# Around a mixture-of-experts stage: bias tables cleared by DMA, biases over 64 partitions, routing work moved in the order

## The diff under test

- `bt` (three buffers) is no longer cleared by GpSimd but by three DMAs that read zeros from DRAM, issued in the last batch's attention.
- The biases are split over 64 partitions of 320 numbers instead of 8 partitions of 2560. `bt` has the layout of eight blocks of 160, and the bias matmuls read it with a stride.
- The choices and gates (`R`, `G`) of layer 1 are made for batches 0 to 4 near the start of the last batch's attention, and their running counts (`PS`, 0) as well; batches 5 to 7 follow at the end. Before it was 0 to 5 at unit 9 of the last batch.
- ScalarE takes the gates' exponential at `G` instead of `R`.
- At the end of the attention the transposes `LX` of batch 6 come before `O3` of batch 7.
- The gates `G` come before the first table, and the second table comes behind tile 0's first products. `lane` and `gate_parts` get memory of their own.
- Two weight splits of the first mixture (`V` 2 and 3) move out of the attention into steps 0 and 2 of the first mixture; the others come at other units.

```diff
-            if layer == 0 and b == 6 and u == 11:
-                order.append(("V", 0))
             if layer == 0 and b == 7:
-                order += {3: [("V", 1)], 6: [("V", 2)], 9: [("V", 3)]}.get(u, [])
-            if layer == 0 and b == 6 and u == 9:
-                order += [("R", 0, 0), ("G", 0, 0)]
-            if layer == 1 and b == 7 and u == 9:
-                order += [("R", 1, 0), ("G", 1, 0)]
+                order += {3: [("V", 0)], 9: [("V", 1)]}.get(u, [])
+            if layer == 0 and b == 6:
+                order += {9: [("R", 0, 0)], 11: [("G", 0, 0)]}.get(u, [])
+            if layer == 1 and b == 7:
+                order += {1: [("R", 1, 0)], 3: [("G", 1, 0)], 4: [("PS", 0)]}.get(u, [])
...
-    order += [("O1", last), ("O2", last), ("O3", last), ("LX", s, B - 2), ("RL", layer, B - 2)]
+    order += [("O1", last), ("O2", last), ("LX", s, B - 2), ("O3", last), ("RL", layer, B - 2)]
...
-        order += {1: [("GT", 0, 0)], 6: [("LX", 1, B - 1)], 7: [("RL", 0, B - 1), ("R", 0, 1), ("G", 0, 1)],
+        order += {0: [("V", 2)], 2: [("V", 3)]}.get(i, [])
+        order += {1: [("GT", 0, 0)], 6: [("LX", 1, B - 1)], 7: [("RL", 0, B - 1), ("R", 0, 1)], 8: [("G", 0, 1)],
                   9: [("GT", 0, 1)]}.get(i, [])
...
-    order = [("LX", 3, B - 1), ("RL", 1, B - 1), ("R", 1, 1), ("PS",), ("TB", 0), ("G", 1, 1), ("TB", 1)]
+    order = [("LX", 3, B - 1), ("RL", 1, B - 1), ("R", 1, 1), ("PS", 1), ("G", 1, 1), ("TB", 0)]
...
         if j < TILES:
             order.append(("HT", j, 0))
+        if j == 0:
+            order.append(("TB", 1))
...
-    b_lo = sb("b_lo", [E, 2, FF + D], F32R, bias_low)
+    b_lo = sb("b_lo", [BQ * E, 2, BW], F32R, bias_low)
...
-        return slice(6, B) if s[2] else slice(0, 6)
+        return slice(5, B) if s[2] else slice(0, 5)
...
+            elif s == ("ST", 2 * B - 1, 2):
+                sp.wait_ge(slots_zeroed, 16)
+                sp.wait_ge(st_ready, UNITS * (2 * B - 1))
+                sp.wait_ge(qm_ready, 2 * B)
+                for part in bt:
+                    sp.dma_start(part[:].bitcast(F32).rearrange("p q f -> p (q f)").rearrange("p (r d) -> p r d", d=D),
+                                 x_rows[0:SPARE].unsqueeze(1).to_broadcast((SPARE, (FF + D) // D, D))).then_inc(bt_zeroed, 16)
...
-            if l == 1:
-                pool.wait_ge(st_ready, UNITS * (2 * B - 1))
-                for i, part in enumerate(bt):
-                    pool.memset(part[:].bitcast(F32), 0.0).then_inc(bt_zeroed, 1)
-                    pool.wait_ge(bt_zeroed, i + 1)
             for b in range(B - 3, B - l):
                 norm_rows(l, b)
...
-                ins = pe.matmul(dst, pick_bias[w][:], bt[j % 3][:, f], start=False, stop=True)
+                ins = pe.matmul(dst.rearrange("p (q f) -> p q f", f=FF // BQ), pick_bias[w][:],
+                                bt[j % 3][:, 4 * m:4 * m + 4, 0:FF // BQ], start=False, stop=True)
...
-            pe.matmul(dst[:, 0:D], pick_bias[0][:], bt[j % 3][:, FF:FF + D], start=False, stop=True).then_inc(product, 1)
+            pe.matmul(dst[:, 0:D].rearrange("p (q f) -> p q f", q=BQ), pick_bias[0][:], bt[j % 3][:, :, FF // BQ:BW],
+                      start=False, stop=True).then_inc(product, 1)
...
-                "R": router_exp, "H0": gelu, "W": experts1_high, "BB": biases1_high, "XT": rows_high,
+                "G": router_exp, "H0": gelu, "W": experts1_high, "BB": biases1_high, "XT": rows_high,
...
-            for b in range(1, B):
-                after(dve.tensor_tensor(off[:, b + 1], off[:, b], cnt[:, 1, b], ALU.add))
+            for b in range(rows.start, rows.stop):
+                if b == 0:
+                    after(dve.tensor_copy(off[:, 1], cnt[:, 1, 0]))
+                else:
+                    after(dve.tensor_tensor(off[:, b + 1], off[:, b], cnt[:, 1, b], ALU.add))
+            if s[1] == 0:
+                return
```

## The computation

```python
x = x + tanh(g_xattn[0]) * xattn0(layernorm(x), ctx, fside)     # 16 heads of 16
x = x + tanh(g_ffn[0])   * ffn0(layernorm(x))                   # 8 experts, hidden 128, gelu
x = x + tanh(g_xattn[1]) * xattn1(layernorm(x), ctx, ctx, mask)
x = x + tanh(g_ffn[1])   * ffn1(layernorm(x))

def ffn1(x, Wr, br, W1, b1, W2, b2, W3, b3):                    # 8 experts, hidden 1024
    xt = x.reshape(800, 256)
    pr, idx = top_k(xt @ Wr + br, 2)
    cw = scatter(softmax(pr), idx)                              # 800 x 8, two nonzero per row
    for e in range(8):
        h = silu(xt @ W1[e] + b1[e]) * (xt @ W2[e] + b2[e])
        y = y + (h @ W3[e] + b3[e]) * cw[:, e:e + 1]
    return y
```

## Where the time went without the edit

| | before |
|---|---|
| median time | 745.35 us |
| profiled execution, its span | 746.33 us, 744.6 us |
| busy share PE, DVE, ACT, GpSimd | 82%, 72%, 55%, 34% |
| chain that ended last: PE, DVE, ACT, GpSimd | 61%, 17%, 5%, 1% |
| PE busy from 236 to 256 us (first mixture) | 14.86 us of 20 |
| PE busy from 476 to 512 us (choices to tile 0) | 12.79 us of 36, clock 0.50 |
| PE busy from 560 to 720 us (tiles) | 160.00 us of 160, clock 1.00 |
| DMA share from 512 to 535 us | 0.91, at 302 GB/s |
| ACT's rounding of tile 0's fourth weight piece | begins 503.65 us, takes 1.06 us |
| gather of tile 0's rows issued by GpSimd | 503.23 us |

### Profiler output for the unedited kernel

One profiled execution on the slowest core, in us unless ns is written; L12 is line 12 of the kernel. 1 busy time (PEld: TensorE's weight loads), 2 busy tenths in 40 slices (PEclk: granted clock), 3 DMA queues, 4 the chain that ended last, 5 costly groups with the idle time before them and its releaser, 6 DMA issues.

```text
span 744.6 us, 15086 instructions
## 1 busy us (share of the span) xinstructions
PE 614.1 (82%) x4755; PEld 514.4 (69%) x4755; DVE 538.1 (72%) x1408; ACT 406.1 (55%) x722; POOL 249.5 (34%) x440
## 2 busy tenths in 40 slices
PE   3558898889778895888999986526899999999993
PEld 2546787777567784657777775425788888888883
DVE  4586667677539677384777773666999999999981
ACT  2125767678845433225555545114778777877760
POOL 5424255545463000262264424202123322232311
PEclk9677989999759897769999998555999999999997
DMA  5623353337000120333554330047836523552112
GB/s 144 146 78 106 79 127 82 83 82 188 5 5 1 29 68 1 92 80 95 121 129 95 75 73 8 9 160 246 292 92 199 155 65 97 133 142 77 30 16 58
DMA packets 52165, 70.05 MB, mean 94 GB/s; under 512 B 8030, under 2 KB 46698, under 8 KB 52074
## 3 DMA queue, kind: packets, MB, share of 16 engines
q1 hardware_dynamic: 44648, 60.85, 29.4%
q0 software_dynamic: 4864, 5.45, 4.4%
q10 hardware_dynamic: 2578, 2.80, 1.5%
HBM read 79.36 MB, written 5.37 MB: 114 GB/s over the span
## 4 chain that ended last, share of the span: by engine, by line
PE 61%; DVE 17%; issue 9%; ACT 5%; SPq 3%; DMA 2%; POOL 1%; ACTq 1%; DVEq 0%; POOLq 0%
PE bank L759 39%; DVE junk L1399 4%; PE bank L876 3%; PE bank L855 3%; SPq L406 3%; PE bank L1016 2%; PE bank L889 2%; PE bank L1025 2%; DMA ks<-k_hi 1%; PE bank L898 1%; ACT pT L1165 1%; DVE e_lo L1590 1%; PE bank L989 1%; DVE xres L1567 1%; PE bank L820 1%
## 5 line engine op out<-in xcount | busy, mean ns | idle before, releaser
L1590 DVE TENSOR_TENSOR e_lo<-e_raw,e_hi 128x1024 fp32r<-128x1024 f32 x120 | 142.5, 1217 | 9.5 <-ACT e_hi L1216 9.5
L1216 ACT ACTIVATE e_hi<-e_raw 128x1024 fp32r<-128x1024 f32 x120 | 122.8, 1059 | 15.6 <-DMA e_raw<-in_L_ffn_W_dram 13.1
L855 PE MATMUL bank<-ks,qm 98*100 98x362 f32 x256 | 88.7, 400 | 20.3 <-DVE mx L1399 12.8
L876 PE MATMUL bank<-qm,ks 98*128 98x200 f32 (+1 forms) x384 | 85.7, 310 | 5.0 <-ACT pT L1165 1.8
L739 POOL DMA_INDIRECT sums<-yo,goal x20 | 31.7, 1583 | 163.0 <-DVE yo L1682 163.0
L1170 ACT ACTIVATE pT<-bank,maskT 128x400 f32<-128x400 f32 (+1 forms) x96 | 55.9, 593 | 38.8 <-PE bank L876 37.5
L876 PEld LDWEIGHTS bank<-qm,ks 98*128 98x128 f32 (+1 forms) x384 | 64.9, 205 | 12.4 <-issue 6.8
L759 PE MATMUL bank<-e_hi,xst_hi 128*128 128x512 f32 x160 | 67.3, 421 | 6.4 <-DVE xst_lo L1658 4.2
L855 PEld LDWEIGHTS bank<-ks,qm 98*100 98x100 f32 x256 | 44.3, 185 | 40.9 <-DVE mx L1399 28.4
L759 PE MATMUL bank<-e_hi,h_hi 128*128 128x256 f32 (+1 forms) x224 | 66.2, 296 | 7.1 <-DVE xres L1567 4.3
L1399 DVE CUSTOM_DVE_ANT_0 junk<-bank,mrow 100x361 f32<-100x361 f32 x128 | 61.4, 528 | 13.6 <-PE bank L855 13.5
(11 more groups left out here) (290 smaller groups left out, 1499.2 us busy)
## 6 DMA issues: line engine op xcount, KB each, us to landing
e_raw<-in_L_ffn_W_dram SPq DMA_DIRECT2D x120, 512.0 KB
ks<-k_hi SPq DMA_DIRECT2D x126, 90.5 KB, 2.2
ks<-k_lo SPq DMA_DIRECT2D x56, 90.5 KB, 2.2
cnat<-in_ctx_dram SPq DMA_DIRECT2D x16, 256.0 KB, 2.8
qs<-q_hi SPq DMA_DIRECT2D x30, 100.0 KB, 2.2
cnat<-in_ctx_dram SPq DMA_DIRECT2D x16, 105.0 KB, 3.0
qs<-q_lo SPq DMA_DIRECT2D x12, 100.0 KB, 2.2
mrow_i<-in_mask_Bx1x1xS_ik_dram SPq DMA_DIRECT2D x8, 141.0 KB
```

The lines of the kernel that those rows point to most:

```text
L855: pe.matmul(bank[2 + x_ % 3][0:S, 0:NK + 1], qm[n % 3][:, h, :], ks[n % 3][:, h // 2, :], start=True, stop=True).then_inc(sn_ready, 1)
L876: ins = pe.matmul(bank[U % 2][0:KT[t], c:c + 2 * S], ks[n % 3][:, g2, 128 * t:128 * t + KT[t]], qm[n % 3][:, 2 * g2:2 * g2 + 2, :], start= ...
L1216: act.activation(e1[j % 2][0][:, c], e1_raw[:, c], ACT.Copy).then_inc(r_high, 1)
L1590: dve.tensor_tensor(e1[j % 2][1][:, c], e1_raw[:, c], e1[j % 2][0][:, c].bitcast(F32), ALU.subtract)\
```

## Expected

PE was taken as full in the second mixture's tiles, so gains come only where PE waits: 3.5, 3.3, 1.3, 2 and 6 less 1 us, minus 1.5, plus 0.5, about 14 us. Forecast 731 us, 8 in 10 between 724 and 738.

## Measured

The edit saved 2.5% of the run time.

The changed kernel takes 724.84 us, the median of four runs from 722.81 to 727.05 us, against 744.25 us for the kernel before in the same comparison, 19.4 us less by the medians. The ratio is 0.975, 95% interval 0.9718 to 0.9782, or 18.6 us less. The forecast was 731 us with a range from 724 to 738 us.

The account below looks back on a forecast made before the run.

Parts of the forecast that it names:

- the second table: Before tile 0: its 3.57 us and the gates ahead hold tile 0 back; moving them gains 6 us, less about 1.
- largest term: The gain before tile 0 from moving the second table and gates: 6 us, of which about 1 is given back.
- the clear: Last batch of layer 1: GpSimd's clearing of bt delays batch 5's layer norm; DMAs instead gain 3.3 us.
- layer 0's splits and gates: Two weight splits moved into the first mixture cost 1.5 us there and gain about 0.5 in the attention.
- the bias split: First mixture: 2.33 us on ScalarE and 2.81 on VectorE fall below half a microsecond each; about 3.5 us off.
- choices and transposes: End of layer 1's attention: choices off the last head normalisation gain 1.3 us; transposes and counts moved ahead, about 2 more.
- The rival: Tiles: strided bt reads double the 100 bias matmuls, 0.23 us more each; tiles grow 23 us, time near 754 us.

## Looking back

### Why the forecast held in its total and missed in its largest term

The main cause of the 18.6 us is four shortened stretches outside the tiles, each shown by undoing one part alone against 724.84 us: the biases spread over 64 partitions (back on 8 partitions: 730.66 us, and the first mixture 5.0 us longer), the clear by DMA instead of GpSimd (back on GpSimd: 730.29 us, the last batch 3.55 us longer), the transposes of batch 6 ahead of the last output product (back behind it: 728.09 us, which is not clear of 724.84, and 1.6 us and 1.3 us longer at the ends of the two attentions), and layer 0's splits and gates at other places (put back: 727.93 us, about 2 us by the stretches). Their differences in ratio, 0.0097, 0.0078, 0.0026 and 0.005, sum to 0.0251, and the change gained 0.025; each ratio has an interval of 0.003 to 0.006 to either side, so that this agreement may be chance and the sizes are taken from the stretches. These sizes make about 13.5 us of the 18.2 by which the stretches of the two profiles differ; most of the rest was not undone by itself.

**What failed: the second table.** The forecast took the 3.57 us of the second table and the gates before it as what held tile 0 back, and booked 6 us, less 1. With both put back ahead of tile 0 the kernel took 723.62 us, and the stretch from VectorE's operation ahead of the tables (`lane`) to tile 0 grew by 0.4 us. The step that failed is the start that the forecast gave tile 0, some 508.5 us of the profile before instead of 514.54: it took the gather's issue and landing of the kernel before as given. There VectorE had only the small operations of the gates to do beside the first gather, as its weight remainders waited behind the second table, and the issue took 1.11 us. Moved up, they run right beside the gather: its issue takes GpSimd 3.49 us, PE waits 10.4 us for tile 0's rows, and then 0.8 us more for those of tile 1, which it turns ahead of tile 0's products too and whose gather is issued behind the first. In three other runs with this order the issue took 4.63 us, and tile 0 began 12.45 to 12.78 us after `goal`, the copy of the slots' rows, where the kernel before took 12.39. With the remainders held back until the first gather was issued, the issue took 1.11 us and tile 0 began 8.08 us after `goal` instead of 11.59. So 3.5 of the 5 us were there, and were lost to this collision.

The Trainium skill, "SBUF — State Buffer", section "Who interferes with whom", says that a VectorE instruction with two SBUF inputs contends with a GpSimd instruction that reads SBUF. The remainders have two SBUF inputs and the gather reads its indices there; this case's traces agree for the first gather, 3.49 us beside them and 1.11 without. They also show gathers that such an instruction did not hold up: of the 16 later ones in the changed kernel, each beside VectorE's remainders, 11 took 2.00 to 2.03 us and 5 took 0.99.

**What was undersized: the bias split.** The forecast took 3.5 us off for 2.33 and 2.81 us that fall below half a microsecond each. The split itself lost 4.2 us (to 0.45 and 0.48), and the stretch 5.0: with the split back on 8 partitions two steps of the mixture each grew by 2.5 us. In the first PE waited 2.38 us for VectorE. In the second it waited for nothing and was busy throughout, at a granted clock of 0.50 instead of 1.00, the lower of its two levels, for 5.96 us instead of 3.49. The forecast had the wait and no term for the clock behind it.

**What was right: the clear.** Booked at 3.3 us; with GpSimd clearing again PE waited 4.1 us for the layer norm behind the clear, the last batch (the stretch between the last two evacuations, ScalarE's copies of the head sums) grew by 3.55 us, and the kernel to 730.29 us. The size hangs on the clock of the profile compared: the changed kernel's last batch ran at 0.64, and against a run at 1.00 the difference is 6.5 us. No cost of the three DMAs shows: beside them the last batch took 11.31 us in that run.

**What was partly right: choices and transposes.** Taking the choices off VectorE in the last batch was booked at 1.3 us, of which the trace shows some 0.8. Moving the transposes of batch 6 ahead of the last output product and the counts ahead was booked at 2 us in layer 1; the stretch from the last evacuation to `goal` fell by 2.34 us, of which the transposes gave 1.3 by one pair of profiles; two other runs with the changed order were 1.1 us longer there, so this size is uncertain. Overlooked was that the same line of the order serves layer 0, where they gave 1.6 us.

**What had the wrong sign: layer 0's splits and gates.** The forecast charged 1.5 us for two splits in the first mixture and saw 0.5 in the attention. The charge was too low: the first three steps fell by 2.2 us without them. But it left out the gates. With choices and gates in one place ScalarE waits 1.62 us for VectorE in the middle of the attention's exponentials; with the old places put back, batch 6 took 2.65 us more, 1.04 of it the split that came back there, and the eighth step of the mixture 1.39. The net is a gain of about 2 us.

**The rival did not come.** The strided bias operand was the forecast's way to 754 us. From tile 0 to the end it took 229.49 us with the stride and 229.83 us without.

So 731 us lay 6 us from the result by cancellation, which is luck: over 4 us too much for the table, and too little for layer 0's order, for both transposes and for the bias split. What stays open: the last batch runs at a granted clock of 0.64 in the changed kernel's profile and at 1.00 in another run with the same work there, 14.27 against 11.31 us, and no run shows what decides it. Open too is what remains in front of tile 0: with the remainders held back, PE still waits 2.04 us for tile 1's rows between turning tile 0's and tile 0's products, and no run turned them later.

### What to carry to other kernels

When a wait is taken away, ask what the released work will run beside: here VectorE's remainders were let go at the very moment at which GpSimd issued the one gather that PE waited for, and most of the gain was lost until they were held back by 2.2 us. When one list sets the order of several engines, an item that needs two of them, one behind the other, is cheaper split into two items some steps apart. Small tensors on few partitions cost their length: 2560 numbers on 8 partitions took 2.33 and 2.81 us, made PE wait in one step and were followed by a step at half the clock, which cost as much as the wait; 320 on 64 took 0.45 and 0.48.

### What the hardware showed that was not expected

- An indirect gather took GpSimd 0.94 to 1.12 us to issue with VectorE idle or on small operations. Beside VectorE's 128x1024 subtractions of two SBUF operands the first gather took 3.49 us, and 4.63 us in three of the other runs. The second and third gather, which met them when they had been held back, took 1.92 and 1.94 us instead of 0.97 and 0.95. But the overlap alone does not decide. The two gathers below, in the changed kernel, both met such a subtraction: in the first case VectorE began it with the gather, and in the second 0.06 us ahead of it. So it is for all 128 gathers behind the fourth in the eight profiles: the 48 that began 0.00 to 0.05 us ahead of the subtraction took 0.98 to 1.00 us, and the 80 that began 0.04 to 0.08 us behind its start took 2.00 to 2.04.

```profile
515.97 0.99 POOL L735 DMA_INDIRECT xs<-x_rows,goal  x1 [0.30 <-issue]
...
526.72 2.02 POOL L735 DMA_INDIRECT xs<-x_rows,goal  x1 [0.30 <-issue]
```

- The same last batch took 11.17 to 11.31 us at a granted clock of 1.00 in three profiles, and 14.27 and 14.40 at 0.64 in two. In the profile of the changed kernel the clock stands at 1.00 from 425 to 438 us, with PE busy for 11.97 of 13.26 us; its mean is 0.77 from there to 442, with PE busy for 3.02 of 3.80 us, and it stands at 0.50 from 442 to 447, with PE busy throughout. In the run with both tables ahead of tile 0, PE was busy for 12.04 of 13.27 us before, and the clock stayed at 1.00.
